# Attention on one core: SP's loads and stores of an image moved to its first step, and mixing handed over bank by bank

### Which function is being tuned?

```python
qgr = jnp.linalg.qr(q, mode='reduced')[0]
kgr = jnp.linalg.qr(k, mode='reduced')[0]
dots = jnp.einsum('bhnd,bhmd->bhnm', qgr, kgr)
attn_g = dots * dots * grassman_scale
cat = jnp.concatenate([attn_g, attn_g], axis=1)
mixed = jnp.einsum('oc,bcnm->bonm', conv_w, cat) + conv_b[None, :, None, None]
attn = jax.nn.softmax(mixed, axis=-1)
out = jnp.einsum('bhnm,bhmd->bhnd', attn, v)
out = out.transpose(0, 2, 1, 3).reshape(Bs, Ns, C)
return out @ proj_w.T + proj_b          # added to h
```

### Which lines change?

SP's turn for an image waits until mixing of the image before is complete, in place of waiting for a residual first. It then loads qk and rinv of the third image ahead and v of the next image, then stores the image three before, whose residual belongs to the turn before, and then loads h of the image before this one. The semaphore `mixed` counts banks instead of steps: PE waits for the exponentials of a bank, not of both, before mixing into that bank again, and DVE waits for its bank alone. The engines' order of instructions on PE, DVE and ACT stays, except that PE has a second wait and a second fence (an increment of a semaphore) between the two banks.

```diff
             load_v(0, 0)
-            load_v(0, 1)
             load_qk(1, 0)
 
             def image(i, b):
-                if exists(*before(i, b, 2)):
-                    store(*before(i, b, 2))
-                load_h(i, b)
+                sp.wait_ge(mixed, 2 * NQ * (2 * i + b))
+                sp.sem_inc(sp_fence)
                 if exists(*after(i, b, 3)):
                     load_qk(*after(i, b, 3))
-                if exists(*after(i, b, 2)):
-                    load_v(*after(i, b, 2))
+                if exists(*after(i, b)):
+                    load_v(*after(i, b))
+                if exists(*before(i, b, 3)):
+                    store(*before(i, b, 3))
+                if exists(*before(i, b)):
+                    load_h(*before(i, b))
 
             attention_walk(sp, image)
+            store(B // 2 - 2, 1)
+            load_h(B // 2 - 1, 1)
...
-                pool.wait_ge(mixed, atleast0(NQ * (g - 1)))
+                pool.wait_ge(mixed, atleast0(2 * NQ * (g - 1)))
...
-                pe.wait_ge(exp_done, 2 * n)
-                pe.sem_inc(fence)
                 for s in range(2):
+                    pe.wait_ge(exp_done, atleast0(2 * n + s - 1))
+                    pe.sem_inc(fence)
                     for u in range(2):
                         rows, to = HALF_ROWS * s, HALF_ROWS * u
                         last = nc.tensor.matmul(mix_ps[s][to:to + HALF_ROWS, 0:2 * N], mix_w[rows:rows + HALF_ROWS, :],
                                                 by_query[b][rows:rows + HALF_ROWS, 2 * q + u, :], start=True, stop=True)
-                last.then_inc(mixed, 1)
+                    last.then_inc(mixed, 1)
...
-                dve.wait_ge(mixed, n + 1)
                 for s in range(2):
+                    dve.wait_ge(mixed, 2 * n + s + 1)
                     nc.vector.tensor_reduce(low[q % 2][:, s, :], mix_ps[s][:, 0:2 * N].rearrange("p (c n) -> p c n", c=2),
                                             AX_X, ALU.min).then_inc(lows_done, 1)
```

More of the change, by code:

```diff
@@ L1021, in attend @@
             "weighed", "raw_done", "laid", "inv_done", "scaled", "returned", "o_t_done", "projected", "res_done"))
-        fence, pool_fence = sem("fence"), sem("pool_fence")
+        fence, pool_fence, sp_fence = sem("fence"), sem("pool_fence"), sem("sp_fence")
         block = ctx.enter_context(nc.Block())
```

### What does the profiler show before the change?

How to read it: one execution, slowest core, us unless ns; L and a number is a source line. 1 busy time by engine, 2 the same in 40 slices (tenths; PEclk the granted TensorE clock), 3 DMA queues, 4 the chain that set the end, 5 groups by cost and what they waited for, 6 DMA issues and landing times. The chain is left out here.

```text
span 3395.0 us, 83056 instructions
## 1 busy us (share of the span) xinstructions
PE 2714.6 (80%) x28296; PEld 1580.9 (47%) x28296; DVE 2310.4 (68%) x4462; ACT 1919.6 (57%) x3844; POOL 987.1 (29%) x1739
## 2 busy tenths in 40 slices
PE   7888887499991029989889898898989888577776
PEld 3434433377770015545545455455545454345454
DVE  7999999444546936656656566565666556688888
ACT  5666666133330016666766666666766665477776
POOL 0000000000000045556555555565565653000000
PEclk9888889699995557888988888888999889788988
DMA  2222221144444034545555555555555553122222
GB/s 67 64 66 66 65 64 61 53 132 133 130 131 57 0 92 123 146 130 145 143 138 142 139 139 145 138 146 131 140 149 139 146 132 90 53 76 70 76 70 70
DMA packets 338595, 356.24 MB, mean 105 GB/s; under 512 B 187211, under 2 KB 270252, under 8 KB 338414
## 3 DMA queue, kind: packets, MB, share of 16 engines
q0 software_dynamic: 125920, 180.22, 19.9%
q1 hardware_dynamic: 172446, 164.13, 17.3%
q10 hardware_dynamic: 40176, 11.21, 1.5%
HBM read 114.51 MB, written 71.96 MB: 55 GB/s over the span
## 5 line engine op out<-in xcount | busy, mean ns | idle before, releaser
L1152 POOL DMA_DIRECT2D d_by_query<-d_by_head x1536 | 884.9, 585 | 113.7 <-issue 55.8
L1412 DVE TENSOR_REDUCE d_low<-d_mix_ps 128x2 f32<-128x456 f32 x768 | 449.9, 628 | 644.5 <-PE d_mix_ps L1215 644.5
L1344 ACT ACTIVATE d_prob<-d_mix_ps,d_low 128x228 f32<-128x228 f32 x1536 | 567.0, 452 | 418.4 <-DVE d_low L1412 418.3
L1215 PE MATMUL d_mix_ps<-d_by_query,d_mix_w 64*64 64x456 f32 x3072 | 437.1, 641 | 171.1 <-DMA d_by_query<-d_by_head 124.1
L1422 DVE COPY d_prob_t<-d_turn_ps 128x480 f32<-128x480 f32 x768 | 465.4, 648 | 0.8 <-PE d_turn_ps L1229 0.8
L1336 ACT ACTIVATE d_by_head<-d_dots_ps 120x1368 f32<-120x1368 f32 x256 | 335.9, 1312 | 108.4 <-PE d_dots_ps L1200 104.0
L1229 PEld LDWEIGHTS d_turn_ps<-d_ident,d_prob 60*128 60x128 f32 x6144 | 244.3, 152 | 323.9 <-issue 323.9
L1622 PE MATMUL e_hid_ps<-e_part,e_w1q 96*128 96x384 bf16 x1368 | 286.1, 356 | 86.1 <-DVE e_part L1775 86.1
L1200 PE MATMUL d_dots_ps<-d_k_on,d_q_on 16*120 16x228 f32 x3072 | 303.4, 417 | 9.0 <-issue 5.8
L1229 PE MATMUL d_turn_ps<-d_ident,d_prob 60*128 60x60 f32 x6144 | 298.7, 244 | 0.9 <-DVE d_prob_t L1422 0.9
L1187 PE MATMUL d_dots_ps<-d_qk_t,d_rinv_wide 32*32 32x228 f32 x3072 | 90.9, 403 | 211.9 <-DVE d_mix_w L1405 210.2
(11 more groups left out here) (168 smaller groups left out, 4354.8 us busy)
## 6 DMA issues: line engine op xcount, KB each, us to landing
d_by_query<-d_by_head POOLq DMA_DIRECT2D x1536, 106.9 KB, 3.6
s_qk_t<-b_qk_t SPq DMA_DIRECT2D x64, 342.0 KB, 3.0
d_qk_t<-s_qk_t SPq DMA_DIRECT2D x64, 342.0 KB, 5.9
a_window<-windows SPq DMA_DIRECT2D x49, 306.0 KB, 2.8
a_patch_t<-patches_t SPq DMA_DIRECT2D x49, 256.0 KB, 2.9
s_h<-d_res SPq DMA_DIRECT2D x128, 85.5 KB
e_h<-s_h SPq DMA_DIRECT2D x38, 288.0 KB, 3.6
e_h_again<-s_h SPq DMA_DIRECT2D x38, 288.0 KB, 2.9
```

Source lines behind the costliest of these rows:

```text
L1152: pool.dma_start(by_query[b][to:to + HG * (SUB - 1) + 1:HG], by_head[k][SLOTS * SUB * s:SLOTS * SUB * (s + 1), slot, :]).then_inc(relayed[ ...
L1215: last = nc.tensor.matmul(mix_ps[s][to:to + HALF_ROWS, 0:2 * N], mix_w[rows:rows + HALF_ROWS, :], by_query[b][rows:rows + HALF_ROWS, 2 * q ...
L1344: last = nc.scalar.activation(prob[q % 2][s][:, c, 0:N], mix_ps[s][:, N * c:N * c + N], ACT.Exp, scale=-1.0, bias=low[q % 2][:, s, c:c + 1])
L1412: nc.vector.tensor_reduce(low[q % 2][:, s, :], mix_ps[s][:, 0:2 * N].rearrange("p (c n) -> p c n", c=2), AX_X, ALU.min).then_inc(lows_done, 1)
```

### How fast was the old version?

| what | value |
|---|---|
| median of 3 runs | 3401.68 us (3399.16 to 3410.8) |
| the profiled execution's own time | 3396.65 us |
| its span in the profile | 3395.0 us |
| mean granted clock of PE | 0.857 of full speed |
| busy share of the span: PE, DVE, ACT, POOL | 80%, 68%, 57%, 29% |
| mixing matmuls begun from 1300 to 2850 us | 2976 of 3072 records, 48 for an image: 62 images in 1550 us, 25.0 us each |
| in the same 1550 us, PE busy in four stretches of 300 us from 1500 on | 264.5, 271.5, 271.5, 263.1 us, at a clock of 0.90, 0.88, 0.87, 0.92 |

### Did it help?

Faster: a run takes 3.8% less time than it did.

The changed kernel takes 3274.94 us (3261.92 to 3282.35) against 3401.03 us (3399.16 to 3410.8), medians of four executions each: 126 us less, a ratio of 0.962 with a 95% interval of 0.9583 to 0.9656. The profiled execution took 3282.35 us, its span is 3280.5 us, and the mean granted clock of PE rose from 0.857 to 0.871.

What follows compares the result with a forecast made beforehand. PE, though not alone, was taken to bound the attention stage; 124 us of relay waits plus 30 us from the hand-over, 154, less 45 for the clock, gave 109 us less: 3295 us, 8 times in 10 between 3235 and 3370.

Steps and rivals of the forecast that it cites:

- The loop: Attention stage: residual, SP's store and loads up to rinv, its arrival at POOL, then 13.8 us of relay issues make the relay late.
- the waits for by_query that would go: PE before an image's first mixing: with rinv loaded earlier the relay starts about 6 us sooner, saving up to 124 us.
- the hand-over by banks: Mixing in the attention stage: DVE and ACT start earlier, taking about 30 of PE's other 47 us of waiting.
- the clock's term: PE in the attention stage: hardly resting, its mean clock falls by 0.04, costing 2.3 ns per instruction, about 45 us.
- The other side: Mixing on PE: second wait and fence end the four matmuls' overlap, adding 350 us, about 3590 us; held unlikely (slower: 0.10).

### Why the prediction came close, and which steps of it failed

The kernel was forecast to take 3295 us, and it took 3275. The loop was read rightly, and breaking it is what made the kernel faster. But the waits for by_query that would go were put twice too high, the hand-over by banks was credited with a gain where it costs, and the clock's term had the wrong sign. That the sum came out close is in part luck.

**The loop: right, and the main cause.** The prediction held that the first mixing of an image waited for the relay, because on POOL the relay stood behind the work on rinv, and SP loaded rinv only after a residual. With qk and rinv alone issued ahead of the store, and nothing else changed, the kernel took 3161 us in place of 3393 (the kernel before in that series), 233 us less; PE's waits for by_query fell from 124.1 to 4.1 us. In the changed kernel POOL no longer waits for rinv either (545 us before). With the hand-over by banks alone and the loop in place, nothing was gained (ratio 1.0005). So breaking this loop is the cause of the gain of 126 us, and by itself it is worth more than the change as a whole.

**The wait that would go: mis-sized, 64 us for 124.** The prediction took all of PE's 124 us of waiting for by_query away, as if moved traffic cost nothing. 59.8 us stayed. The relay was to start when its buffer came free; it waits 103 us for that, but 414 us for ACT's squares. And SP's v, store and h now run while the relay runs; its transfers land in 5.9 us in place of 3.6, at 0.71 of the DMA engines' time in place of 0.53. With these loads and the store held back until four steps of mixing are done, the landing time was 3.7 us, the wait 14.2 us, and the kernel took 3141 us, 134 us less than the changed one. With the hand-over by the step the same delay brought 3231 us down to 3162, and the landing time from 6.3 to 3.7 us. The Trainium skill says in "DMA: Bandwidth & Descriptors", section "SWDGE vs HWDGE vs iDMA", that transfers issued by GpSimd and those issued by SP are fed into different queues inside each DMA engine, which takes turns between them. The packets of POOL's queue agree with that: the same 125920 of them take 26.5% of the engines' span in place of 19.9%. That so few bytes of SP's (v, store and h are 513 KB an image, against 2.6 MB of the relay) cost the relay this much was measured, but no run says which of these transfers does it.

**The clock: the step that failed.** The prediction said that PE would hardly rest and that the clock would fall by 0.04 for it, and took 45 us off (its own figures, 15 ns for 0.27 of clock, give 2.2 ns and 42 us). In the 1200 us from 1300 to 2500 PE's clock stood at

| kernel | PE busy in 1200 us | clock | PE's busy us per 1000 instructions | waits for by_query in the stage |
|---|---|---|---|---|
| before | 1075.6 | 0.88 | 73.7 | 124.1 |
| changed | 1149.7 | 0.90 | 73.7 | 59.8 |
| SP's new turn alone | 1128.3 | 0.96 | 69.0 | 39.4 |
| only rinv and qk earlier | 1156.3 | 0.99 | 66.9 | 4.1 |
| that, with the relay made late | 1037.1 | 0.87 | 74.4 | 190.5 |

(Busy us per 1000 instructions is the busy time divided by the count of the same row, 1075.56 / 14.597 and so on. The changed kernel's value also holds the longer mixing steps of the hand-over by banks: with SP's other traffic held back it is 67.9 with banks and 66.8 by the step, both at a clock of 1.00.) Of these kernels the one that rests least has the highest clock. The trace of before shows the order of events, in stretches of 4 us:

```profile
2340.00:2344.00 4.00, 3.62 (x55) 1.88 (x52) 2.30 (x4) 3.29 (x7) 2.06 (x4) 1.00 0.85 190
2344.00:2348.00 4.00, 0.00 (x0) 0.00 (x0) 0.00 (x0) 1.07 (x1) 0.00 (x0) 0.85 0.96 196
2348.00:2352.00 4.00, 1.53 (x8) 0.34 (x8) 0.00 (x0) 0.00 (x0) 0.39 (x1) 0.50 0.18 41
2352.00:2356.00 4.00, 4.00 (x39) 2.69 (x39) 2.80 (x6) 1.48 (x4) 3.90 (x7) 0.50 0.32 85
...
2364.00:2368.00 4.00, 4.00 (x64) 1.86 (x60) 1.45 (x3) 2.62 (x7) 3.39 (x7) 0.50 0.56 158
```

PE waits from 2343.6 to 2350.5, the clock falls to 1.2 GHz during the wait, and the work behind it runs at half the clock. The prediction had compared stretches of 25 us, where a stretch of much PE work at 0.73 (2575 to 2600) looks as if the work were the cause. The rest that brought the clock down lies just ahead of it, from 2571.3 to 2574.8:

```profile
2550.00:2575.00 25.00, 20.75 (x313) 12.01 (x314) 15.34 (x29) 17.90 (x35) 14.72 (x26) 1.00 0.56 143
```

```profile
2574.82 1.22 PE L1215 MATMUL d_mix_ps<-d_by_query,d_mix_w 64*64 64x456 f32 x8 [3.49 <-DMA d_by_query<-d_by_head]
...
2579.65 1.80 PE L1215 MATMUL d_mix_ps<-d_by_query,d_mix_w 64*64 64x456 f32 x8
```

It is so throughout the stage. Apart from the one that it starts in, the kernel before has 25 stretches at 1.2 GHz there, 365 us together; the changed kernel 16, with 222 us; the one with only rinv and qk earlier 2, with 27 us. Each began in, or right behind, a rest of PE of more than 1 us. Making the relay late on purpose in a kernel at 0.99 settled it: 186 us more of waiting brought the clock to 0.87, with 32 stretches at 1.2 GHz, and 133 us more of PE's busy time. So each us that PE stood for by_query cost another 0.7 us of slower work there. The Trainium skill states the same direction in "TensorE: Matmul & The Clock Gate", Part 1 ("The HAM clock gate"): "the default state is throttled, and activity releases the throttle". These traces agree: behind a rest the same mixing step takes 1.80 us in place of 1.00.

This also says why moving qk and rinv alone gave 233 us when all of PE's waits for by_query were 124: the waits gave 120 us, and PE's busy time fell by 124 (2714.6 to 2590.7), while the waits for the exponentials grew by 11 (46.4 to 57.8). That is 233 of the 237 us between the two spans. In the changed kernel the waits were halved, but there were still 29 of them, and the clock gained only 0.02.

**The hand-over by banks: the mechanism right, the sum wrong.** The prediction gave it 30 of 47 us. It took 43.6 us of PE's waits for the exponentials away (46.4 to 2.8), but a step's mixing stretches where the second bank isn't free yet: to 1.25 us in the median, in place of 1.00, in 127 steps of the changed kernel. Alone it gave nothing (ratio 1.0005, 0.9983 to 1.0026). Inside the change it made the kernel slower, by 44 us (29 us when each is taken against its own runs of the kernel before): without it, with SP's new turn, the kernel took 3231 us. There the waits for by_query were 39.4 instead of 59.8 us and the clock 0.96 instead of 0.90. With SP's other traffic out of the relay's way it was 20.5 us faster than the hand-over by the step (3141.0 against 3161.5, with intervals that overlap a little). That it costs with SP's traffic beside the relay, and doesn't without, is shown. That it does so because PE is done sooner and then stands longer, into the low clock, fits these numbers but is argued.

**Why the sum came out close.** Forecast: -124 for the relay, -30 for the hand-over, +45 for the clock, -109 in all. Measured in the two profiles: -64 for by_query, -44 for the exponentials, and -5 of PE's busy time over the span (2714.6 to 2709.9), in which a higher clock pays for 26 us more of mixing; in all -113, of the spans' -114.5. With mixing's 26 us set against the hand-over, it brought 18 us and not 30, and the rest of PE's work took 31 us less, where the forecast had 45 us more. So a clock term of the wrong sign, 76 us off, made up for a relay term 60 us too large: that part of the agreement is luck.

**The other side.** The rival, that the second wait and fence end the overlap of the four mixing matmuls and double mixing's 437 us, isn't borne out: alone the hand-over brought mixing to 476.9 us, 9% more, and the kernel took 3396 us, as before.

### What carries over to other kernels?

A transfer that an in-order queue issues behind a wait it doesn't need can close a loop over several images: look for the engine with the largest wait for a DMA even if it is off the critical path, and ask what stands ahead of that DMA on its issuer. Move that transfer and nothing else: here its neighbours, moved along with it, ran against the traffic that they were to make room for, and took back 70 us, and 134 us where mixing was handed over by banks. Price a long wait of PE at more than its length, since the work behind it can run at the low clock (here 0.7 to 1.0 us more for each us of waiting for by_query: 133 for 186 us, 124 for 120 us); and judge a clock from stretches shorter than a wait, since longer ones mix cause and effect.

### What did the runs show of the hardware that was not expected?

- PE's clock fell with its rests, not with its load: 0.99 to 1.00 at a PE busy 96 to 99% of 1200 us, 0.87 with 33 rests of 5.8 us on average in the stage (190.5 / 33). Short rests did nothing of the kind: with only rinv and qk earlier, PE waited 192 times for the exponentials, 0.3 us each, and the clock was 0.99.
- After a rest of about 7 us the clock stayed at 1.2 GHz for some 14 us of uninterrupted work in the kernel with the relay made late (from 2010.5 on), and for some 20 us in the kernel before (from 2350.5 on). Elsewhere it was less: with the relay made late, after a rest of 5.6 us, some 9 us (from 2064.1 on).
- 24 transfers of 107 KB for an image went from 3.6 to 5.9 us of landing time when SP's v, store and h, a fifth of their bytes (513 KB against 2.6 MB), ran beside them, and back to 3.7 us when these were held back.
- A wait between matmuls that run side by side in different quarters of the array doesn't end the overlap if it is already met: the four of a step took 1.00 us in the median with and without it, and 1.25 us where it wasn't met.
